# Four places of a fused two-layer transformer kernel: order of the first transfers, two normalisation seams, and the bank of the last shift

**Trace summary.** The page is one execution under the profiler, slowest core; times in us unless marked ns, Lnnn a source line. Parts: engine busy times, 40 slices in busy tenths (PEclk is TensorE's granted clock), DMA queues, the critical chain, the costliest instruction groups (busy, mean ns, idle before and its releaser), DMA issues.

```text
span 283.4 us, 4895 instructions; the slowest of 8 cores (281.8 to 283.4 us)
## 1 busy us (share of the span) xinstructions
PE 264.0 (93%) x1711; PEld 178.3 (63%) x1716; DVE 189.5 (67%) x431; ACT 183.8 (65%) x375; POOL 115.9 (41%) x104
## 2 busy tenths in 40 slices
PE   6997899999999898999999989999999989799992
PEld 2674677677767655888888845454545443398682
DVE  3654566665666566596867685899989613819866
ACT  2248677777677632998888605957676676189730
POOL 5589999999940014010009049970000000504001
PEclk9799999999999999999999999999999999999998
DMA  6535786940000570002630000000000000000001
GB/s 149 166 93 106 183 217 154 243 107 2 3 0 3 90 208 1 2 0 78 149 76 0 0 0 2 0 0 0 2 0 0 5 0 0 0 2 0 0 2 37
DMA packets 11486, 14.74 MB, mean 52 GB/s; under 512 B 2835, under 2 KB 5293, under 8 KB 11462
## 3 DMA queue, kind: packets, MB, share of 16 engines
q1 hardware_dynamic: 11334, 14.24, 20.2%
q0 software_dynamic: 32, 0.07, 0.2%
q10 hardware_dynamic: 96, 0.13, 0.2%
HBM read 11.52 MB, written 0.28 MB: 42 GB/s over the span
## 4 chain that ended last, share of the span: by engine, by line
PE 63%; ACT 11%; DVE 11%; issue 4%; SPq 3%; DMA 3%; POOL 3%; ACTq 0%; DVEq 0%; POOLq 0%
PE ps L588 9%; PE ps L590 8%; PE ps L589 8%; PE ps L941 6%; PE ps L702 6%; PE ps L952 6%; PE ps L689 5%; ACT pb L1092 5%; PE ps L911 4%; ACT kst L1188 3%; ACT ptt L1102 3%; DVE st L1250 2%; PE ps L667 2%; DMA wo<-wo 2%; PE ps L576 2%
## 5 line engine op out<-in xcount | busy, mean ns | idle before, releaser
L443 POOL TENSOR_TENSOR rstd<-mv,neghalf 128x2 f32<-128x2 f32 x16 | 11.4, 712 | 108.5 <-DVE mv L1259 107.8
L1092 ACT ACTIVATE pb<-ps,nm 128x256 f32<-128x256 f32 (+2 forms) x64 | 33.4, 527 | 20.2 <-DVE nm L1343 20.2
L1343 DVE TENSOR_REDUCE nm<-ps 128x2 f32<-128x512 f32 (+3 forms) x32 | 25.6, 822 | 29.3 <-PE ps L667 26.8
L1452 DVE TENSOR_TENSOR hidl<-hid,hidh 128x1024 fp32r<-128x1024 f32 x26 | 31.5, 1224 | 19.7 <-ACT hidh L1158 19.5
L1212 ACT ACTIVATE pt<-ps 128x512 f32<-128x512 f32 x64 | 34.2, 599 | 15.8 <-PE ps L941 14.8
L1563 DVE TENSOR_REDUCE nm<-ps 128x2 f32<-128x1024 f32 x32 | 38.2, 1221 | 4.3 <-PE ps L911 4.0
L576 PE MATMUL ps<-still 128*128 128x512 bf16 x85 | 25.1, 410 | 4.7 <-DVE mv L1259 2.4
L1158 ACT ACTIVATE hidh<-hid 128x1024 fp32r<-128x1024 f32 x26 | 27.6, 1061 | 0.8
L1102 ACT ACTIVATE ptt<-ps 128x384 f32<-128x384 f32 (+1 forms) x48 | 25.1, 529 | 3.6 <-PE ps L689 2.6
L1154 ACT ACTIVATE hid<-ps,f0b 128x512 f32<-128x512 f32 x36 | 23.1, 680 | 4.2 <-PE ps L590 4.2
L702 PE MATMUL ps<-ptt,v 128*64 128x128 f32 x320 | 22.8, 280 | 1.9 <-ACT ptt L1102 0.9
(11 more groups left out here) (257 smaller groups left out, 587.0 us busy)
## 6 DMA issues: line engine op xcount, KB each, us to landing
f0w<-f0w SPq DMA_DIRECT2D x12, 256.0 KB, 4.9
f1w<-f1w SPq DMA_DIRECT2D x8, 256.0 KB, 7.5
combb<-rows SPq DMA_DIRECT2D x8, 256.0 KB, 5.3
q<-oab SPq DMA_DIRECT2D x30, 64.0 KB, 2.7
f0w_late<-f0w SPq DMA_DIRECT2D x6, 256.0 KB, 6.5
k<-oab SPq DMA_DIRECT2D x8, 64.0 KB, 2.0
wo<-wo SPq DMA_DIRECT2D x4, 128.0 KB, 4.1
x<-x SPq DMA_DIRECT2D x2, 128.0 KB, 2.2
```

The lines of the kernel that those rows point to most:

```text
L1092: act.activation(pb[:, n % 3, s, c], ps[:, s_bank(n, s), c], ACT.Exp, bias=nm[:, n % 4, k:k + 1], accum_out=sums[:, n % 8, k:k + 1]).then_ ...
L1452: dve.tensor_tensor(hidl[:, e % 2, two, :], hid[:, e % 2, two, :], hidh[:, e % 2, two, :].bitcast(F32), ALU.subtract).then_inc(f_lo[k], 1)
```

**Starting point.**

| | before |
|---|---|
| time, median of 3 runs | 285.23 us (285.07 to 285.61) |
| the profiled execution's own time | 285.21 us |
| span of the profiled execution, slowest core | 283.4 us |
| spans of the cores | 281.8 to 283.4 us |
| mean granted clock of TensorE by core | 0.990 to 0.995 |
| TensorE busy | 264.0 us (93%) |
| VectorE busy | 189.5 us (67%) |
| ScalarE busy | 183.8 us (65%) |
| GpSimd busy | 115.9 us (41%) |
| chain that ended last | PE 63%, ACT 11%, DVE 11%, issue 4%, SPq 3%, DMA 3%, POOL 3% |

**Computes.**

```python
x = x + layernorm(attn0(layernorm(x)))   # stage a: 16 heads of 64, 4 key/value heads, rotary, causal, then Wo
x = x + layernorm(ffn0(layernorm(x)))    # stage b: shared expert + 8 experts (128 -> 512 -> 128), top 2 of 8, gelu (tanh)
x = x + layernorm(attn1(layernorm(x)))   # stage c: 16 heads of 8, no mask, no output projection
x = x + layernorm(ffn1(layernorm(x)))    # stage d: 4 experts, top 2, router with a hidden layer, gelu (erf)

def layernorm(x):                         # over the 128 channels, eps 1e-5
    return (x - mean(x)) / sqrt(var(x) + eps)

def attn0(x):
    q, k, v = x @ Wq, x @ Wk, x @ Wv; q, k = rope(q), rope(k)
    att = softmax(where(causal, q k^T / 8, -inf)); return (att v) @ Wo

def ffn0(x):
    comb = top-2 of softmax(x @ router_w.T + router_b), made to sum to 1
    return ffn(x, shared) + sum_e comb[e] * ffn(x, e)

def attn1(x):
    q, k, v = x @ w_Q, x @ w_K, x @ w_V
    return softmax(q k^T / sqrt(8)) v
```

**Modification.**

- SyncE issues the transfers of wo before the key rows, and the first expert's weights after the query rows of the first pair group. Two of the key rows go through ScalarE's queue. The copies of v0 move from ScalarE to VectorE.
- At the end of stage a, the output product of unit 21 comes one step sooner, and so do the statistics, rows and second statistics of the first half of the tokens, among the last units. The first half is normed and turned ahead of the second half's statistics, and TensorE's first products stand before the second half's transposes. There are fewer zero products in this seam.
- At the end of stage b, the second half's last products come after the first half's way back to tokens, and the first half's statistics before the second half's last weighting.
- In stage c, the last group's shift uses bank 3 and comes after all four scores of its step, the last group's scores use the banks in another order, and c_back of the first three groups comes sooner by one step, the first by two.

```diff
--- before.py
+++ after.py
@@ -61,12 +61,19 @@
 SCORES = [("shift", 0)]
 for _q in range(NQ * QUADS):
     SCORES += [("exp", 4 * _q + _g) for _g in range(3)]
-    if _q % QUADS == QUADS - 1 and _q + 1 < NQ * QUADS:
+    if _q % QUADS == QUADS - 1 and _q // QUADS + 1 < NQ - 1:
         SCORES.append(("shift", _q // QUADS + 1))
     SCORES.append(("exp", 4 * _q + 3))
+    if _q == (NQ - 1) * QUADS - 1:
+        SCORES.append(("shift", NQ - 1))
 SCORE_BANK, SCORE_TAKES, _holds = {}, {}, {}
 for _i, _entry in enumerate(SCORES):
-    _bank = (6, 3, 4, 5)[_entry[1] % 4] if _entry[0] == "exp" and _entry[1] >= LAST else (6, 4, 5)[_i % 3]
+    if _entry == ("shift", NQ - 1):
+        _bank = 3
+    elif _entry[0] == "exp" and _entry[1] >= LAST:
+        _bank = (4, 5, 6, 3)[_entry[1] % 4]
+    else:
+        _bank = (6, 4, 5)[_i % 3]
     SCORE_BANK[_entry], SCORE_TAKES[_entry] = _bank, _holds.get(_bank)
     _holds[_bank] = _entry
 PRING = 8
@@ -276,6 +283,8 @@
 
         def norm_count(which, half):
 
+            if which in ("ao", "bi"):
+                return 3 + 2 * half + (which == "bi")
             return 2 * NORMS.index(which) + half + 1
 
         FFN = {"b": dict(n=N0, routed=E0, first=1, b1=f0b1, rb=r0b, b2h=f0b2h, b2l=f0b2l,
@@ -348,10 +357,10 @@
                 sp.dma_start(whole0(e)[:, 0], io["f0w1"][:, e]).then_inc(f0_in[e], 16)
                 sp.dma_start(whole0(e)[:, 1], io["f0w2"][:, e]).then_inc(f0_in[e], 16)
 
-            def key_rows(half):
+            def key_rows(half, tiles=range(2)):
                 for r in range(2):
                     sp.wait_ge(a_turned[0], r + 1)
-                    for s in range(2):
+                    for s in tiles:
                         j = 2 * half + s
                         sp.dma_start(k64[64 * s + HALF * r:64 * s + HALF * r + HALF, half, :],
                                      oab[HALF * j:HALF * j + HALF, 0, r, :]).then_inc(a_k_in[half], 16)
@@ -369,17 +378,17 @@
                 query_rows(p, 0)
                 query_rows(p, 1)
 
-            expert(0)
-            key_rows(0)
-            query_rows(1, 0, (1,))
-            key_rows(1)
-            query_rows(1, 1)
             for s in range(2):
                 for par in range(2):
                     sp.dma_start(
                         wo[64 * s:64 * s + 64].rearrange("p h (m q) c -> p h m q c", q=2)[:, :, :, par, :],
                         io["wo"][64 * par:64 * par + 64].rearrange("p (h x m) c -> p h x m c", h=2, x=2)[:, :, s]
                     ).then_inc(wo_in, 16)
+            key_rows(0)
+            query_rows(1, 0, (1,))
+            key_rows(1, (1,))
+            query_rows(1, 1)
+            expert(0)
             expert(1)
             queries(2)
             expert(2)
@@ -435,10 +444,11 @@
                 ins.then_inc(pool_step, 1)
                 pool.wait_ge(pool_step, steps[0])
 
-            def power(which):
+            def power(which, halves=(0, 1)):
 
                 side = which[1] == "i"
-                for h, half in enumerate(HALVES):
+                for h in halves:
+                    half = HALVES[h]
                     pool.wait_ge(variance, norm_count(which, h))
                     pool.tensor_tensor(rstd[:, side, half], mv[:, side, half, 1], neghalf[:, half],
                                        ALU.pow).then_inc(rs_ready, 1)
@@ -538,8 +548,9 @@
             pool.tensor_tensor(pick1[:], ident[0:2 * E1, 0:E1], ident[0:2 * E1, E1:2 * E1],
                                ALU.add).then_inc(const, 1)
 
-            power("ao")
-            power("bi")
+            for h in range(2):
+                power("ao", (h,))
+                power("bi", (h,))
             centre("a")
             routing("b")
             pool.wait_ge(f_y["b"], DIRECT)
@@ -562,9 +573,10 @@
 
         @block.tensor
         def _(pe):
-            def to_channels(k):
-
-                for h, half in enumerate(HALVES):
+            def to_channels(k, halves=(0, 1)):
+
+                for h in halves:
+                    half = HALVES[h]
                     pe.wait_ge(xn_ready, 2 * "abcd".index(k) + h + 1)
                     for t in range(NB)[half]:
                         last = pe.transpose(ps[:, XT_BANK + h, t % 2 * P:t % 2 * P + P], xn[:, t, :], ident[:])
@@ -578,7 +590,7 @@
             def warm_seam(k, bank):
 
                 before = "abcd"["abcd".index(k) - 1] + "o"
-                counts = (3, 4, 3, 2) if k == "b" else (4, 6, 3, 2)
+                counts = (4, 6, 3, 2)
                 for which, h, count in zip((before, before, k + "i", k + "i"), (0, 1, 0, 1), counts):
                     pe.wait_ge(variance, norm_count(which, h))
                     keep_warm(bank, count)
@@ -750,13 +762,14 @@
                     pe.wait_ge(a_copied, 2)
                 if n == 2:
                     pe.wait_ge(a_copied, 3)
-                if n >= 3:
+                if n >= 3 and n != UNITS:
                     a_output(n - 3)
                 if 2 <= n <= UNITS + 1:
                     a_weighted_values(n - 2)
                 if 1 <= n < UNITS:
                     a_transposes(n - 1)
                 if n == UNITS - 1:
+                    a_output(n - 2)
                     a_transposes(n)
                     keep_warm(2, 1)
                 if n == UNITS:
@@ -848,20 +861,28 @@
                     rows = combt[0:2 * n, t * P:t * P + P]
                     pe.matmul(ps[:, t, 0:C], rows, FFN[k]["b2h"][0:2 * n, :], start=True, stop=False)
                     pe.matmul(ps[:, t, 0:C], rows, FFN[k]["b2l"][0:2 * n, :], start=False, stop=False)
-                part(1, range(NF // 2, NF))
+                if k == "d":
+                    part(1, range(NF // 2, NF))
                 pe.wait_ge(f_acc[k], 1)
                 tokens(acc, HALVES[0])
                 pe.wait_ge(f_last[k], 1)
                 tokens(weighted, HALVES[0], stop=True)
+                if k == "b":
+                    part(1, range(NF // 2, NF))
                 tokens(acc, HALVES[1])
                 pe.wait_ge(f_last[k], 2)
                 tokens(weighted, HALVES[1], stop=True)
 
-            warm_seam("b", 4)
-            to_channels("b")
-
+            pe.wait_ge(variance, norm_count("bi", 0))
+            keep_warm(4, 3)
+            pe.wait_ge(variance, norm_count("ao", 1))
+            keep_warm(4, 2)
+            to_channels("b", (0,))
+            keep_warm(4, 2)
             pe.wait_ge(f0_split, 1)
             first_half("b", 0, rounded("b", 0)[:, 0], rest_of("b", 0)[:, 0], range(NF))
+            to_channels("b", (1,))
+            keep_warm(4, 1)
             second_half("b", 0, rounded("b", 0)[:, 0], rest_of("b", 0)[:, 0], range(NF), f_up["b"])
             pe.wait_ge(xt_ready["b"], 1)
             for t in range(NB):
@@ -1011,11 +1032,14 @@
                 n = q // QUADS
                 steps = range(done, MAXIMA[q])
                 done = MAXIMA[q]
-                early = 3 if n < NQ - 1 else 4
+                early = 3 if q < LAST // 4 - 1 else 4
                 for g in range(early):
                     c_exp_scores(4 * q + g)
                 for m in steps[:1]:
                     c_max_scores(m)
+                if q == LAST // 4 - 1:
+                    pe.wait_ge(c_nm, NQ * STEPS - 1)
+                    c_back(0)
                 if q % QUADS == QUADS - 1 and n + 1 < NQ:
                     c_with_maxima(n + 1)
                 if q > 0:
@@ -1026,8 +1050,7 @@
                 for m in steps[1:]:
                     c_max_scores(m)
                 if NQ * QUADS - 3 <= q < NQ * QUADS - 1:
-                    c_back(q - (NQ * QUADS - 3))
-            c_back(NQ - 2)
+                    c_back(q - (NQ * QUADS - 4))
             for g in range(4):
                 c_weighted_values(NQ * TILES - 4 + g)
             keep_warm(5, 3)
@@ -1102,11 +1125,15 @@
                     act.activation(ptt[:, n % 3, s, 0:width], ps[:, ring_bank("turned", n, s), 0:width],
                                    ACT.Copy).then_inc(a_pt, 1)
 
-            def a_first_queries():
+            def a_first_rows():
 
                 for r in range(2):
                     act.wait_ge(a_turned[1], r + 1)
                     act.dma_start(q64[HALF * r:HALF * r + HALF, 0, :], oab[0:HALF, 1, r, :]).then_inc(a_q_in[0], 16)
+                act.wait_ge(a_turned[0], 2)
+                for r in range(2):
+                    act.dma_start(k64[HALF * r:HALF * r + HALF, 1, :],
+                                  oab[2 * HALF:3 * HALF, 0, r, :]).then_inc(a_k_in[1], 16)
 
             def a_copy(p, bank):
 
@@ -1128,11 +1155,7 @@
             act.wait_ge(wv_in, 16)
             act.activation(wvh[:], wv0[:], ACT.Copy).then_inc(wv_hi, 1)
             a_copy(2, 4)
-            for half in range(2):
-                act.wait_ge(a_v_ps, half + 1)
-                act.activation(v0[:, 2 * half:2 * half + 2, :].rearrange("p t c -> p (t c)"), ps[:, 6 + half, :],
```

(81 more changed lines are left out.)

**Outcome.** Run time stayed within half a per cent, down by 0.48%.

The changed kernel takes 284.37 us (median of 6 runs, 284.24 to 284.57) against 285.42 us of the kernel before beside it (285.07 to 285.98, 6 runs). The ratio is 0.9952, 95% interval 0.9939 to 0.9966: faster by 1.05 us, where 2.9 us had been forecast. The profiled executions took 285.21 us before and 284.32 us after.

The account below looks back on a forecast made before the run. The prediction took TensorE to bound the kernel almost everywhere. It summed 285.2 - 1.6 - 0.3 + 0.1 - 1.3 = 282.1 us, and said 282.3 us as gaps may partly refill, range 281.2 to 284.0 us.

Parts of the forecast that it names:

- stage c: Second attention, last group: less idling as the shift takes no score bank, last products follow the last exponential sooner; 1.3 us won.
- The seam into stage c: From first expert stage to second attention: second half's products come later, its statistics about 0.1 us later; 0.1 us lost.
- the seam into stage b: Into the first expert stage: second half's norm ends as before, only TensorE's first-half products leave its path; 0.3 us won.
- the head: Start of the kernel: waits for query rows and wo both go, and what is won is kept; 1.6 us won.
- the first wait: Head, second head pair's first unit: the 0.99 us wait for query rows should go; 0.7 us won.
- The wait for wo: Head, first output product: the 1.67 us wait for the transfer of wo should go; about 0.8 us won.
- The strongest rival: VectorE delays head and seam by over a microsecond each, leaving about 285.5 us; no chance of its own given.

**Why the prediction was wrong in size: waits that hid other waits.**

**The direction was right, the size was not.** A gain of 2.9 us was forecast (282.3 us, range 281.2 to 284.0) and 1.05 us came. Most of the gain is stage c's: with its edits alone on the kernel before, stage c took 67.4 to 67.5 us in place of 68.1 to 68.2 us on every core, and the stretch behind it 0.1 us less, 0.8 us in all. The seam into stage c takes 0.27 us back, the seam into stage b does next to nothing, and by subtraction some 0.5 us comes from the head. No clean time shows the head's part alone, and the measured gain itself is known to 0.4 us.

**The head was the step that failed: 1.6 us counted, about 0.5 us won.** The forecast took two waits at face value: 0.7 us for the query rows, as ScalarE was without work for 0.73 us while TensorE waited 0.99 us for them, and 0.8 us for wo, the part of a wait of 1.67 us in which TensorE had nothing else. (These add up to 1.5 us; the 0.1 us more has no source.) But the first wait had a second condition behind it: the scores of unit n need the exponentials of unit n - 2. On six of the eight cores of the kernel before, the product that waited 0.99 us for the query rows on the slowest core waited 0.86 us for those exponentials instead, as it does on every core after. From the first scores to it there are 7.25 us on these cores (26.04 - 18.79 on the slowest core after), and 7.39 us on the core with the 0.99 us wait (25.45 - 18.06). The query rows cost 0.14 us, and ScalarE's idle time fell by as much, from 0.73 to 0.59 us. The wait for wo was real, but not on every core: the stretch from the first scores to the first output product was 12.03 to 12.17 us on six cores before and 12.79 and 13.05 us on two, and is 12.03 to 12.04 us on all eight now. The time is that of the slowest core, and other cores were nearly as late for another reason: TensorE had the 1.2 GHz level for about 3 us between 8 and 13 us. In three profiled executions with the old transfers, wo set the latest first output product of all cores back by 0.16, 1.28 and 0.07 us. The forecast also said that what is won there is kept, and nearly all is: cores that wo had made late won back only 0.1 to 0.2 us of it up to the router's products of stage b.

**What decides the slowest core in the head now is mostly the clock.** Of the cores of the changed kernel, five ran in the window from 9 to 13 us at a mean granted clock of 0.57 to 0.71, and three at 1.00. The slowest had their first scores at 18.8 us, the undisturbed ones at 17.4 to 17.9 us. With four more zero products at the very start, TensorE stood still ahead of its first transposes for 0 to 0.9 us in place of 1.2 to 1.8 us; all eight cores kept 1.00, and the latest of them reached the router of stage d 1.0 us sooner (249.48 against 250.49 us). That is one profiled execution; by the spans of four of the cores, over five executions against six, the gain is 0.4 us. The Trainium skill, in "TensorE: Matmul & The Clock Gate", Part 1, says that a block grants the array's clock by how busy the array has been of late; these runs agree, since with nothing but more filling changed no core fell to half.

**The seam into stage b: 0.3 us counted, less than 0.1 us won.** The forecast was right that the second half of the tokens decides, that its norm would stand where it stood (78.73 us after the first output product, against 78.70 us), and that the first half's rows hold up the last accumulations. On VectorE these rows wait 0.52 us for GpSimd's power, and the last accumulation then starts 0.24 us later (73.90 against 73.66 us). The step that failed is the 0.3 us for the first half's products. They start 2.35 us sooner (77.21 against 79.56 us), but most of them had lain in time in which the second half was not ready anyway: TensorE now idles 0.88 us there, and the second half's products start only 0.13 us sooner (80.92 against 81.05 us). With the whole seam put back the stretch over it is 82.37 to 82.47 us, with it 82.38 to 82.43 us. No run puts its parts back one by one, so what each is worth is read from the rows.

**The seam into stage c: 0.1 us lost was counted, 0.27 us measured.** The mechanism was right, the size too small. The second half's last products now come after the first half's way back to tokens, VectorE stands idle for 0.58 us until that half is back, and the rows come only after the statistics of both halves, so that an earlier first half is worth nothing. With this seam alone put back, the stretch fell from 57.4 to 57.15 us.

**Stage c: 1.3 us counted, 0.8 us measured.** The forecast counted two things together: less idle time ahead of the last group, and last products that follow ScalarE's last exponential sooner. The first held: the last group's exponentials start 0.6 us sooner (57.2 against 57.85 us after the first key product), as the shift no longer takes a score bank, and the last exponential ends 0.6 us sooner. The second gave next to nothing: the last product ended 1.14 us behind the last exponential before (238.72 against 237.59 us) and ends 1.08 us behind it now (238.12 against 237.04 us). In the kernel before, the last four products (9 columns each, in four groups of the array) were released together behind the third group's transposes and took 1.04 us; after, the last one alone takes 1.03 us. So those transposes, which had lain under the last exponentials, were in nobody's way. Brought forward they delay the last scores, and ScalarE idles 0.44 us. With them alone put back, stage c took 67.04 to 67.15 us, 0.36 us less, of which 0.09 us is lost behind it. Moving the first group's transposes into the idle time ahead of the last group paid by the same measure: ScalarE stood idle for 0.43 us twice within the last group before, twice after, and once with the third group's transposes put back. "TensorE: Matmul & The Clock Gate" of the Trainium skill (Part 3, Packing small matmuls) says that products in distinct groups of columns run at the same time; the trace agrees, with four in the time of one.

**The strongest rival** of the forecast was that VectorE, with the copies of v0 and a wait for GpSimd ahead of the last accumulations, would delay head and seam by over a microsecond each. It did not: the stretch through the head is 12.03 to 12.04 us on all cores, with the copies on VectorE, and the delay of the last accumulations was 0.24 us, which the rest of the seam makes good.

**What to carry to other kernels.**

Before a wait is counted as gain, look for the next condition that its instruction waits for: a core on which the named wait did not occur shows the floor, here 12.04 us from the first scores to the first output product. Where the slowest of many cores sets the time, take the sum on each core, not on the profiled one alone, for a late transfer on one core and a low clock on another may give the same lateness. Work that lies under another engine's last operations is free where it is, and moving it forward can cost what it takes.

**What the runs showed that was not expected.**

- The time of TensorE's first scores spread over 1.4 us between the cores of one execution (17.36 to 18.80 us). Part of it is when the first transposes start (7.37 to 7.96 us), the rest whether the clock fell at 8 to 13 us: from the first transposes to the first scores it took 9.97 to 9.99 us on the three cores that kept the clock, and 10.58 to 10.99 us on the five that lost it. How busy TensorE was from 6 to 8 us does not alone tell which core is hit: before, core 4 (busy for 0.88 of the 2 us) kept the clock and core 2 (0.66 us) lost it, but after, core 0 (0.66 us) kept it and core 3 (0.79 us) lost it. Only with the gap ahead of the transposes cut from 1.2 to 1.8 us to 0 to 0.9 us did all eight keep it, in the one execution looked at.
- The landing of the same transfer differs much between cores: with the old order of transfers put back, wo, issued at 23.99 us on one core, held its first output product until 31.94 us; on another core of the same execution it was issued at 24.96 us and held nothing up.
- Away from such events the cores agree to a tenth of a microsecond over 80 us, so one profile of eight cores tells effects of 0.1 us that the times, with intervals 0.8 us wide and more, don't.
